# Shifted copy of v in one part per block of 128 tokens, with other engine orders and PSUM banks

## What was changed

The copy of `v` into `vr` is issued once for each block of 128 tokens, behind that block's eviction, and counts one transfer more. The lists of all five engines and the table of banks are replaced; in the lists below the shift by one in `b` of TensorE, ScalarE and VectorE only moves where a body is cut.

```diff
-            def rolled(n):
+            def rolled(n, k):
                 due(sp, s_weigh, at(n - CHUNKS, NG - 1))
-                sp.wait_ge(s_vev, at(n, CBLK - 1, CBLK))
-                sp.dma_start(vr[c][WIN:P, :, :], v[c][0:P - WIN, :, :]).then_inc(vr_in[c], 16)
-                sp.dma_start(vr[c][0:WIN, 1, :], v[c][P - WIN:P, 0, :]).then_inc(vr_in[c], 16)
-                if c == 1:
-                    sp.dma_start(vr[c][0:WIN, 0, :], v[0][P - WIN:P, 1, :]).then_inc(vr_in[c], 16)
+                sp.wait_ge(s_vev, at(n, k, CBLK))
+                sp.dma_start(vr[c][WIN:P, k, :], v[c][0:P - WIN, k, :]).then_inc(vr_in[c], 16)
+                if k == 0:
+                    sp.dma_start(vr[c][0:WIN, 1, :], v[c][P - WIN:P, 0, :]).then_inc(vr_in[c], 16)
+                    if c == 1:
+                        sp.dma_start(vr[c][0:WIN, 0, :], v[0][P - WIN:P, 1, :]).then_inc(vr_in[c], 16)
...
# SyncE's list
             def body(b):
-                run(next_projections, b - 4, 1)
-                run(out_projections, b - 3)
+                run(out_projections, b - 4)
+                run(ffn_weights, b - 4)
+                run(next_projections, b - 4, 0)
+                run(rotated, b - 3, 0)
+                run(next_projections, b - 4, 2)
                 run(rotated, b - 3, 1)
                 run(rotated, b - 3, 2)
+                run(rolled, b - 3, 0)
                 run(rotated, b - 3, 3)
-                run(rolled, b - 3)
-                run(next_projections, b - 3, 2)
+                run(rolled, b - 3, 1)
+                run(next_projections, b - 4, 1)
                 run(next_projections, b - 3, 3)
-                run(next_projections, b - 3, 0)
-                run(ffn_weights, b - 3)
-                run(rotated, b - 2, 0)
...
# TensorE's list, from projection 2 on
+                run(project, b, 2)
+                run(norm, b, 1)
+                run(weigh, b - 1, 3)
+                run(project, b, 3)
+                run(out_project_first, b - 1)
+                run(norm, b, 2)
+                run(out_project, b - 1)
+                run(norm, b, 3)
+                run(values, b, 0)
+                run(mean, b - 1)
+                run(scores, b, 0)
+                run(variance, b - 1)
+                run(scores, b, 1)
+                run(values, b, 1)
+                run(gates, b - 1)
+                run(scores, b, 2)
+                run(ups, b - 1)
+                run(turn, b, 0)
+                run(scores, b, 3)
+                run(turn, b, 1)
...
# ScalarE's list, around the values
+                run(inverse_norms, b - 1, 3)
+                run(values, b - 1, 0)
+                run(squared_deviation, b - 2)
+                run(log_variance, b - 2)
+                run(inverse_deviation, b - 2)
+                run(exponentials, b - 1, 0)
+                run(values, b - 1, 1)
+                run(exponentials, b - 1, 1)
...
```

More of the change, by code:

```diff
@@ L787, in stage2 @@
         BANKS2 = {
[3 rows of a table removed]
-            "var": 3, "gate": 6, "up": 2, "out": 1,
[3 rows of a table added]
+            "var": 2, "gate": 0, "up": 6, "out": 5,
         }
@@ L969, in weigh @@
                 pe.wait_ge(s_vev, at(n, CBLK - 1, CBLK))
-                pe.wait_ge(vr_in[chunk(n)], 16 * (2 + chunk(n)) * (layer(n) + 1))
+                pe.wait_ge(vr_in[chunk(n)], 16 * (3 + chunk(n)) * (layer(n) + 1))
                 o = take(f"weigh{g}", n)
@@ L1045, in body @@
             def body(b):
[L1046 to L1074, removed]
+                run(ffn_out, b - 2)
+                run(weigh, b - 1, 0)
+                run(weigh, b - 1, 1)
+                run(project, b, 0)
+                run(turn, b - 1, 2)
+                run(project, b, 1)
+                run(turn, b - 1, 3)
+                run(weigh, b - 1, 2)
+                run(norm, b, 0)
+                run(project, b, 2)
[18 more added lines that the diff above has]
+                run(turn, b, 1)
             pe.wait_ge(const_in, 32)
@@ L1117, in values @@
                 due(act, s_weigh, at(n - CHUNKS, NG - 1))
-                due(act, vr_in[chunk(n)], 16 * (2 + chunk(n)) * layer(n))
+                due(act, vr_in[chunk(n)], 16 * (3 + chunk(n)) * layer(n))
                 if chunk(n) == 0:
-                    due(act, vr_in[1], 16 * 3 * layer(n))
+                    due(act, vr_in[1], 16 * 4 * layer(n))
                 act.wait_ge(s_v, at(n, k, CBLK))
@@ L1164, in body @@
             def body(b):
+                run(turned, b - 2, 3)
+                run(turned_heads, b - 2, 2)
+                run(log_norms, b - 1, 0)
+                run(inverse_norms, b - 1, 0)
+                run(squares, b - 1, 2)
+                run(log_norms, b - 1, 1)
+                run(turned_heads, b - 2, 3)
+                run(inverse_norms, b - 1, 1)
+                run(squares, b - 1, 3)
+                run(tables, b)
+                run(log_norms, b - 1, 2)
+                run(inverse_norms, b - 1, 2)
+                run(log_norms, b - 1, 3)
+                run(inverse_norms, b - 1, 3)
[6 more added lines that the diff above has]
+                run(exponentials, b - 1, 1)
+                run(gelu, b - 2)
+                run(exponentials, b - 1, 2)
                 run(turned, b - 1, 0)
                 run(turned, b - 1, 1)
-                run(tables, b)
                 run(exponentials, b - 1, 3)
                 run(turned_heads, b - 1, 0)
+                run(turned_heads, b - 1, 1)
                 run(squares, b, 0)
-                run(turned_heads, b - 1, 1)
                 run(turned, b - 1, 2)
                 run(squares, b, 1)
[L1174 to L1195, removed]
             act.wait_ge(cleared, 1)
@@ L1224, in body @@
             def body(b):
-                run(square_sums, b - 1, 1)
-                run(add_rotated, b - 1, 0)
                 run(add_rotated, b - 1, 1)
@@ L1236, in body @@
                 run(square_sums, b, 0)
+                run(square_sums, b, 1)
+                run(add_rotated, b, 0)
             for x in xm:
@@ L1354, in body @@
             def body(b):
[L1355 to L1361, removed]
+                run(finish, b - 3, 3)
                 run(row_max, b - 3, 0)
-                run(finish, b - 3, 3)
                 run(less_max, b - 3, 0)
@@ L1371, in body @@
                 run(denominators, b - 3, 1)
+                run(row_max, b - 3, 2)
                 run(inverse_denominators, b - 3, 1)
-                run(row_max, b - 3, 2)
                 run(less_max, b - 3, 2)
@@ L1382, in body @@
                 run(inverse_denominators, b - 3, 3)
+                run(rotate_cos, b - 2, 0)
                 run(rotate_sin, b - 2, 0)
-                run(rotate_cos, b - 2, 0)
+                run(rotate_cos, b - 2, 1)
                 run(rotate_sin, b - 2, 1)
-                run(rotate_cos, b - 2, 1)
                 run(finish, b - 2, 0)
                 run(rotate_sin, b - 2, 2)
+                run(rotate_cos, b - 2, 2)
+                run(finish, b - 2, 1)
+                run(rotate_sin, b - 2, 3)
+                run(rotate_cos, b - 2, 3)
+                run(residual, b - 3)
+                run(finish, b - 2, 2)
+                run(centre, b - 3)
             dve.wait_ge(mask_in, 32)
```

## What the kernel has to compute

```python
DIM, DEPTH, HEADS, DIM_HEAD, WINDOW = 128, 6, 16, 64, 32
def attn_layer(x, Wqkv, qs, ksc, Wo):
    q, k, v = heads(x @ Wqkv)
    q, k = rotary(l2norm(q) * qs), rotary(l2norm(k) * ksc)
    # a window of 32 queries sees its own 32 keys and the 32 before
    bk2, bv2 = look(k), look(v)
    sim = jnp.einsum('bhwie,bhwje->bhwij', bq, bk2) * 8.0
    attn = softmax(where(mask, -max, sim))
    out = jnp.einsum('bhwij,bhwje->bhwie', attn, bv2)
    return out @ Wo
def ffn_layer(x, g, bln, W1, b1, W2, b2):
    xn = layernorm(x) * g + bln
    a, gate = jnp.split(xn @ W1 + b1, 2, -1)
    return a * gelu(gate) @ W2 + b2
for i in range(DEPTH):
    x = attn_layer(shift_tokens(x), ...) + x
    x = ffn_layer(shift_tokens(x), ...) + x
```

## Where the time went without the edit

| | before |
|---|---|
| median of 3 runs | 686.85 us (685.36 to 687.7) |
| profiled execution, its own time | 686.06 us |
| its span, slowest core | 684.3 us (cores 677.7 to 684.3) |
| busy: TensorE / VectorE / ScalarE / GpSimd | 503.0 / 504.9 / 478.0 / 342.3 us |
| on the chain that ended last: TensorE, DMA | 44%, 10% |
| TensorE waiting for `vr`, from 260 to 660 us | 4.6 us in 7 waits |
| one group of scores on TensorE, in the chain | 1.10 us |

### One profiled run, no edit

One profiled execution on the slowest core, in us unless ns is written; L12 is line 12 of the kernel. 1 busy time (PEld: TensorE's weight loads), 2 busy tenths in 40 slices (PEclk: granted clock), 3 DMA queues, 4 the chain that ended last, 5 costly groups with the idle time before them and its releaser, 6 DMA issues.

```text
span 684.3 us, 19334 instructions; the slowest of 8 cores (677.7 to 684.3 us)
## 1 busy us (share of the span) xinstructions
PE 503.0 (74%) x7840; PEld 355.6 (52%) x7888; DVE 504.9 (74%) x1023; ACT 478.0 (70%) x777; POOL 342.3 (50%) x226
## 2 busy tenths in 40 slices
PE   2643301234457475999999999999999999999984
PEld 1312200112123344767686868686768676867663
DVE  1799999999982184777778776877687868787842
ACT  2169999999795364586767676776768676868542
POOL 2025977878620182637363636464646454545410
PEclk9755555555565598999999999999999999999996
DMA  8000000000000147251936183717370737072610
GB/s 225 31 0 2 0 0 1 0 0 1 0 1 0 58 109 179 75 137 34 237 105 150 33 216 102 175 32 189 108 195 16 191 110 191 21 190 55 161 28 15
DMA packets 37751, 57.72 MB, mean 84 GB/s; under 512 B 3808, under 2 KB 30944, under 8 KB 36384
## 3 DMA queue, kind: packets, MB, share of 16 engines
q1 hardware_dynamic: 37664, 56.49, 32.3%
HBM read 19.26 MB, written 0.26 MB: 29 GB/s over the span
## 4 chain that ended last, share of the span: by engine, by line
PE 44%; DMA 10%; issue 3%; ACT 3%; SPq 3%; DVE 2%; POOL 2%; POOLq 0%; ACTq 0%; DVEq 0%
PE pb L919 12%; PE pb L982 7%; DMA vr<-v 6%; PE pb L994 5%; PE pb L935 5%; DMA qkn<-nf 3%; PE pb L928 3%; PE pb L954 3%; PE pb L964 2%; PE pb L1016 2%; SPq L850 2%; PE pb L999 2%; PE pb L1034 1%; DVE nf L1273 1%; POOL m L1215 1%
## 5 line engine op out<-in xcount | busy, mean ns | idle before, releaser
L283 POOL TENSOR_TENSOR W<-W 128x1280 f32<-128x1280 f32 x47 | 108.0, 2320 | 70.9 <-ACT W L479 70.9
L1254 DVE TENSOR_TENSOR m<-pb,tab 128x1024 f32<-128x1024 f32 x96 | 111.9, 1217 | 26.6 <-ACT sq L1090 25.8
L479 ACT ACTIVATE W<-S,lam 128x512 f32<-128x512 f32 (+3 forms) x256 | 118.3, 550 | 17.8 <-DVE lam L590 16.7
L1221 POOL TENSOR_TENSOR pr<-pr,rsum 128x512 f32<-128x512 f32 x48 | 49.5, 1042 | 157.1 <-DVE rsum L1301 157.1
L1215 POOL TENSOR_TENSOR m<-m 128x1024 f32<-128x1024 f32 x48 | 112.2, 2358 | 0.0
L595 DVE BATCH_NORM_STATS2 stats<-W 128x6 f32<-128x512 f32 (+3 forms) x256 | 103.4, 478 | 1.2 <-ACT W L485 0.7
L1273 DVE SCALAR_TENSOR_TENSOR nf<-pb,m 128x1024 f32<-128x1024 f32 x48 | 58.7, 1222 | 37.6 <-POOL m L1215 16.1
L1209 POOL TENSOR_TENSOR sqs<-sq 128x512 f32<-128x512 f32 x48 | 61.1, 1275 | 42.7 <-ACT sq L1090 42.6
L1090 ACT ACTIVATE sq<-pb 128x1024 f32<-128x1024 f32 x48 | 49.1, 1025 | 25.8 <-PE pb L919 25.8
L954 PE MATMUL pb<-qkn 64*32 64x64 f32 x3072 | 52.7, 218 | 9.9 <-DMA qkn<-nf 2.9
L1095 ACT ACTIVATE pb<-pb,cst 128x512 f32<-128x512 f32 x48 | 31.6, 659 | 39.4 <-PE pb L935 39.4
(11 more groups left out here) (141 smaller groups left out, 1037.8 us busy)
## 6 DMA issues: line engine op xcount, KB each, us to landing
qkn<-nf SPq DMA_DIRECT2D x96, 256.0 KB, 3.9
vr<-v SPq DMA_DIRECT2D x12, 768.0 KB, 6.1
wqkv_sb<-wqkv SPq DMA_DIRECT2D x12, 384.0 KB, 6.0
wqkv_odd<-wqkv SPq DMA_DIRECT2D x12, 384.0 KB, 6.0
wo_sb<-wod SPq DMA_DIRECT2D x6, 512.0 KB, 4.1
vr<-v SPq DMA_DIRECT2D x18, 128.0 KB, 6.5
w_sb<-w1d SPq DMA_DIRECT2D x6, 341.0 KB, 6.2
rope<-consts SPq DMA_DIRECT2D x1, 1536.0 KB, 12.2
```

What stands on the lines that cost most here:

```text
L283: engine.tensor_tensor(w, w, w, ALU.mult).then_inc(square_due(i, h)[0], 1)
L479: ins = nc.scalar.activation(W[:, i % WRING, h, c], S[:, q % SRING, h, c], ACT.Abs_reciprocal_sqrt, bias=lam[:, q, m:m + 1])
L1221: nc.gpsimd.tensor_tensor(x, x, rsum[:, g % 2, :].unsqueeze(2).broadcast_to([P, 8, 2 * WIN]), ALU.mult)\
L1254: nc.vector.tensor_tensor(out[:, g % 2, :, :].rearrange("p b n -> p (b n)"), bank(f"qk{g}"), tab[:, n % 2, kind, :, :, :].rearrange("p b a ...
```

## Measured

New time over old: 1.0114, so slower.

The changed kernel takes 694.28 us (median of six runs, 693.49 to 695.83) against 686.33 us of the kernel before in the same runs. The ratio is 1.0114, with a 95% interval of 1.0093 to 1.0134: slower by 1.1%. 681.5 us was forecast, with a range of 676 to 689. The spans of the eight cores of the profiled execution have a median of 686.3 us (before 680.7) and a maximum of 692.5 us (before 684.3).

What follows compares the result with a forecast made beforehand. TensorE was taken to set the pace in the second part. 686.85 - 5 (bodies) - 2 (fill) + 1.5 (new small waits) gave about 681.5 us, 8 in 10 between 676 and 689.

Steps and rivals of the forecast that it cites:

- the fill: Ahead of the second part's first weighing: TensorE idles 3.46 us; an earlier first piece should save about 2 us.
- the wait for the shifted copy: Bodies of the second part: first weighing follows the shifted copy's landing; 0.4 to 2.5 us won where 0.5 are needed.
- The estimate for the later part: After the second v block's eviction: a 96-partition piece of 384 KB lands in 4.5 to 6.6 us instead of 8.1.
- the 1.5 us charged for new small waits: Scores 1 earlier and projection 3 later: new small waits, charged at 1.5 us in the sum.
- the gain in the bodies: Second part: bodies average 34.82 against 34.33 us for the shortest, 0.5 us each, 5 us over some ten bodies.
- The rival that was named: Next layer's first projection: weights queued behind last block's shifted copy, 2 us late in five layers, about 692 us; slower 0.20.

## Looking back

### Why the prediction was wrong

The first weighing of each body was seen to wait for the shifted copy; the split was to end that wait, gain about 5 us in the bodies and 2 us in the fill (the start of the second part, up to the first weighing), and cost 1.5 us in new small waits. The kernel became 1.1% slower instead.

**Right: the wait for the shifted copy goes.** Between 260 and 660 us the weighings waited 3.6 to 5.1 us per core for it before and on no core after. The estimate for the later part holds as well: 4.5 to 6.6 us from the second eviction to the landing were forecast. Counted in the traces over the twelve steps of all eight cores, the median is 5.7 us (3.9 to 7.2), against 8.1 us before. Its sum counted 0.6 us of issue twice, as the 3.9 and 6.0 us that it starts from run from the start of the issue.

**Wrong: the 1.5 us charged for new small waits. This is the step that failed.** It looked at TensorE's order (scores earlier, one projection later) and not at SyncE's. The split put the first part of the shifted copy ahead of the copy of the rotated q and k of group 3, the last of the four groups of heads. SyncE issues its list in order. In one body of core 4, group 3's values were ready at 433.77 us, SyncE was busy with three pieces of the shifted copy until 435.63, and group 3's copy then landed at 443.27, while TensorE had been idle for 2.06 us before its last scores. That is the main cause of the loss: the scores waited 9.8 to 17.3 us per core for that copy, and the time rose by 1.1%. One line shows it: with group 3's copy put ahead of the first part, and nothing else touched, the kernel took 682.54 us in place of 694.28, which is 0.5% under the kernel before (ratio 0.9948, 0.9923 to 0.9972), and those waits fell to 1.0 to 1.9 us. So what had been charged at 1.5 us cost some 11.7 us. The reverse holds too: the kernel before, with only the split and this bad order, slowed to 706.33 us (ratio 1.0288), and with the order turned it came back to a ratio of 1.0058.

**Right in kind, hidden by the loss: the gain in the bodies.** The forecast was that a new order can win what the bodies last beyond the shortest one before, 34.33 us, some 5 us in all. From the first step's first weighing to the last step's, the median of the eight cores is 385.1 us before and 387.3 us after the change; with the order mended it is 378.5 us, 6.6 us less than before, and bodies of 34.16 us appear, TensorE busy 33.58 us of each.

**Wrong, also with the order mended: the fill.** 2 us were to be saved there, on a wait of 3.46 us seen on core 4. That core was the exception: in the kernel before, TensorE stood idle just ahead of its first weighing for 4.1 us on core 4, but for a median of 1.5 us over the eight cores (0.4 to 4.1). From the first squares of q and k to the first weighing, the median of the cores is 26.4 us before, 28.9 us after, as the scores wait for group 3's copy there too, and 26.9 us with the order mended.

**Luck: the mended kernel's 682.54 us stands 1 us from the 681.5 that was forecast.** Its bodies gained 6.6 us instead of 5, its fill lost 0.5 us instead of gaining 2, and its end, from the last step's first weighing on, which the forecast left out, is 1.3 us longer than before (medians 28.8 and 30.1 us). What makes the end longer was not tried.

**The rival that was named did not happen.** A quarter of the next layer's projection weights, loaded behind the shifted copy, was to come too late. No projection on any core waits for a load in the trace after. Its price does not add up either: 2 us in each of five layers on top of 681.5 give about 692 us only if the copy's wait is gone, and not, as was said, with that wait left in place. The other side was reached by another way, which a look at what each moved DMA is put ahead of would have found.

**The new lists alone are no gain.** With the shifted copy whole again, behind group 3's copy, they took 2.07% longer than the kernel before (ratio 1.0207, 1.0155 to 1.0258), as the weighings then waited 10.4 to 16.4 us per core. The split alone, in the better order, was no gain either (ratio 1.0058, 1.0032 to 1.0084): with the old lists the shifted copy is complete 8.1 us after the second eviction with and without the split. Only both together, in the right order on SyncE, are faster.

The Trainium skill, "DMA: Bandwidth & Descriptors", section "Issuing engines are not separate DMA queues", says that starting DMAs from several engines only saves issue time on the sequencer, "which is usually small relative to the DMA itself". In this trace one piece of the shifted copy held SyncE for 0.63 to 1.31 us, where a 384 KB piece lands in a median of 5.0 us; but the row of three held it for 2.78 us (432.85 to 435.63), and that was not small for the copy behind it. Over all steps and cores group 3's copy landed a median of 8.5 us after its values were finished, against 5.8 us with the order mended; 1.5 of these 2.7 us are the later issue. Issuing the pieces from another engine was not tried.

### What to carry to other kernels

When a large DMA is split so that its first part can start earlier, ask what that part now stands ahead of on its queue, and when the thing behind it is needed. A part that has slack should stand behind a copy that has none, even if its own data is ready first. Read the list of the issuing engine with the same care as that of the engine that sets the pace. Look at a wait on all cores before you count on its end: the fill's wait here had a median of 1.5 us, not the 3.46 us of the one core that was read. And test a bundle of changes by its combinations: here each half alone was slower.

### What the runs showed of the hardware

The time for which SyncE is held by an issue does not follow the size of the copy. In the changed kernel the 384 KB part took a median of 0.60 us to issue and the 128 KB piece right behind it 1.33 us (core 4). With group 3's copy put ahead of it, so that the 384 KB part was issued close behind two others, it took 1.30 us (at 430.43) and the 128 KB piece behind it 0.59 us. In the kernel before, the 768 KB piece took a median of 0.57 us and the third in its row, of 128 KB, 2.39 us. So the same piece is cheap or dear by what was issued just before it; what makes it so was not tried.
